# One-hot histogram of 64 by 50 values, squares on ScalarE, and a merged last stage in a four-layer graph network

### Which function is being tuned?

```python
def _layernorm(x, axis=-1, eps=1e-05):
    m = jnp.mean(x, axis=axis, keepdims=True)
    v = jnp.var(x, axis=axis, keepdims=True)
    return (x - m) / jnp.sqrt(v + eps)
...
        deg = jax.ops.segment_sum(jnp.ones((edge_dst.shape[0],), dtype=h.dtype), edge_dst, num_segments=n)
...
        agg = jax.ops.segment_sum(edge_attr, receivers, num_segments=x.shape[0])
        node_inputs = jnp.concatenate([x, agg], axis=-1)
        h = jax.nn.relu(node_inputs @ W1 + b1)
        x_new = h @ W2 + b2
        return x_new
...
    x = _layernorm(x + _L0_gnn_ref(x, src, dst), axis=-1)
    x = _layernorm(x + _L1_gnn_ref(x, edge_index), axis=-1)
    x = _layernorm(x + _L2_gnn_ref(x, edge_index, edge_type_4, L2_gnn_W, L2_gnn_att_vectors, L2_gnn_confounder_probs, L2_gnn_edge_importance, L2_gnn_bias), axis=-1)
    x = _layernorm(x + _L3_gnn_ref(x, edge_attr_128, edge_index, L3_gnn_W1, L3_gnn_b1, L3_gnn_W2, L3_gnn_b2), axis=-1)
```

### Which lines change?

The receiver is split at 64 instead of 128: one-hot arrays of 64 and 50 values for 128 and 25. Behind the sum, the [64, 50] counts are copied to SBUF, and two products with the identity put even columns on partitions 0 to 63 and odd ones on 64 to 127. In three of the kernel's four normalisations, `normalise` is split into `centre`, `square_sums` (ScalarE, five Squares with an accumulated sum, then the root) and `scale_to`; the next group is centred before the last is scaled. The first layer's normalisation keeps the old form. The normalisation behind attention moves into the last stage, group by group ahead of its tiles; its scaling writes X directly, and the second bias is added a group at a time. The last layer's weights are loaded one stage earlier.

```diff
--- before.py
+++ after.py
@@ -305,8 +306,8 @@
...
-                    dve.tensor_scalar(dlo[:], dsts[:], P - 1, None, ALU.bitwise_and).then_inc(split, 1)
-                    dve.tensor_scalar(dhi[:], dsts[:], 7, None, ALU.arith_shift_right).then_inc(split, 1)
+                    dve.tensor_scalar(dlo[:], dsts[:], HALF - 1, None, ALU.bitwise_and).then_inc(split, 1)
+                    dve.tensor_scalar(dhi[:], dsts[:], 6, None, ALU.arith_shift_right).then_inc(split, 1)
                     dve.wait_ge(split, 3)
@@ -358,12 +362,12 @@
...
                             dve.tensor_tensor(
-                                hlo[b][:], iol[0:125, :].unsqueeze(1).to_broadcast([125, HIST_COLS, P]),
-                                dlof[:, cols].unsqueeze(2).to_broadcast([125, HIST_COLS, P]), ALU.is_equal,
+                                hlo[b][:], iol[0:125, 0:HALF].unsqueeze(1).to_broadcast([125, HIST_COLS, HALF]),
+                                dlof[:, cols].unsqueeze(2).to_broadcast([125, HIST_COLS, HALF]), ALU.is_equal,
                             ).then_inc(hot[b], 1)
                             dve.tensor_tensor(
-                                hhi[b][:], iol[0:125, 0:NTILE].unsqueeze(1).to_broadcast([125, HIST_COLS, NTILE]),
-                                dhif[:, cols].unsqueeze(2).to_broadcast([125, HIST_COLS, NTILE]), ALU.is_equal,
+                                hhi[b][:], iol[0:125, 0:2 * NTILE].unsqueeze(1).to_broadcast([125, HIST_COLS, 2 * NTILE]),
+                                dhif[:, cols].unsqueeze(2).to_broadcast([125, HIST_COLS, 2 * NTILE]), ALU.is_equal,
                             ).then_inc(hot[b], 1)
@@ -374,13 +378,15 @@
...
                         dve.wait_ge(counted, 1)
-                        dve.tensor_copy(cnt[:], count_ps[:, 0:NTILE]).then_inc(degrees, 1)
+                        dve.tensor_copy(halved[:], count_ps[0:HALF, 0:2 * NTILE]).then_inc(kept_halves, 1)
+                        dve.wait_ge(joined_halves, 1)
+                        dve.tensor_copy(cnt[:], tile_ps[:, 0:NTILE]).then_inc(degrees, 1)
...
                             for j in range(HIST_COLS):
-                                mm = pe.matmul(count_ps[:, 0:NTILE], hlo[b][:, j, :], hhi[b][:, j, :],
+                                mm = pe.matmul(count_ps[0:HALF, 0:2 * NTILE], hlo[b][:, j, :], hhi[b][:, j, :],
                                                start=False, stop=False, skip_group_check=True)
@@ -395,6 +401,11 @@
...
                         products(0).then_inc(counted, 1)
+                        pe.wait_ge(kept_halves, 1)
+                        for side in range(2):
+                            mm = pe.matmul(tile_ps[HALF * side:HALF * (side + 1), 0:NTILE], ident[0:HALF, 0:HALF],
+                                           halved[:, side:2 * NTILE:2], start=True, stop=True)
+                        mm.then_inc(joined_halves, 1)
@@ -611,6 +622,26 @@
...
             s.link(dve.tensor_tensor(a, a, wide(st[:, 3, :]), ALU.mult))
+
+        def centre(s, dve, g, A, st, centred):
+            a = A[:, cols(g), :]
+            s.link(dve.tensor_reduce(st[:, g, 0, :], a, AX.X, ALU.add))
+            s.link(dve.tensor_scalar(st[:, g, 0, :], st[:, g, 0, :], 1.0 / D, None, ALU.mult))
+            s.link(dve.tensor_tensor(a, a, wide(st[:, g, 0, :]), ALU.subtract))
+            dve.sem_inc(centred, 1)
+
+        def square_sums(act, g, A, squared, st, small, centred, summed_up, std_out, turn):
+            act.wait_ge(centred, turn + 1)
+            for k in range(G):
+                a = act.activation(squared[:, k, :], A[:, g * G + k, :], ACT.Square, accum_out=st[:, g, 1, k:k + 1])
+            a.then_inc(summed_up, 1)
+            act.wait_ge(summed_up, turn + 1)
+            act.activation(st[:, g, 2, :], st[:, g, 1, :], ACT.Sqrt, scale=1.0 / D, bias=small[:, 0:1]).then_inc(std_out, 1)
+
+        def scale_to(s, dve, g, out, A, st, std_out, turn):
+            dve.wait_ge(std_out, turn + 1)
+            s.link(dve.reciprocal(st[:, g, 3, :], st[:, g, 2, :]))
+            s.link(dve.tensor_tensor(out[:, cols(g), :], A[:, cols(g), :], wide(st[:, g, 3, :]), ALU.mult))
@@ -1647,13 +1678,14 @@
...
                 junk = sb("junk", [P, NTILE, D], F32, c2)
-                st = sb("st", [P, 4, G], F32, c2)
+                st = sb("st", [P, NGRP, 4, G], F32, c2)
                 sq = sb("sq", [P, G, D], F32, c2)
+                small = sb("small_term", [P, 1], F32, c2)
                 names = "n2 xo nrm nc lp lm z th f ok y2 xy den c1 c2 t".split()
...
                 V = {n: v[n][:] for n in names}
-                own, roots_in, roots_out, std_in, std_out = (
-                    sem(n, c2) for n in ("own", "roots_in", "roots_out", "std_in", "std_out"))
+                own, roots_in, roots_out, centred, summed_up, std_out = (
+                    sem(n, c2) for n in ("own", "roots_in", "roots_out", "centred", "summed_up", "std_out"))
                 with nc.Block() as block:
@@ -1669,7 +1701,7 @@
...
                         for g in range(NGRP):
-                            roots(act, st, std_in, std_out, g)
+                            square_sums(act, g, X, sq, st, small, centred, summed_up, std_out, g)
@@ -1730,8 +1762,12 @@
...
                         s.need(s.n)
+                        s.link(dve.memset(small[:], LN_EPS))
+                        centre(s, dve, 0, X, st, centred)
                         for g in range(NGRP):
-                            normalise(s, dve, g, X, sq, st, std_in, std_out, g)
+                            if g + 1 < NGRP:
+                                centre(s, dve, g + 1, X, st, centred)
+                            scale_to(s, dve, g, X, X, st, std_out, g)
@@ -2315,6 +2351,10 @@
...
+        Wa = sb("Wa", [P, 2, D])
+        Wb = sb("Wb", [P, D])
+        b1 = sb("b1", [P, 1])
+        b2 = sb("b2", [P, D])
         next_stage()
@@ -2330,6 +2370,7 @@
...
+            last_weights = sem("last_weights", ctx)
             hi = [max(n - CAP, 0) for n in unit_hi]
@@ -2354,6 +2395,10 @@
...
                     clear_last_stage(sp)
+                    sp.dma_start(Wa[:], W1m.rearrange("(a i) o -> i a o", a=2)).then_inc(last_weights, 16)
+                    sp.dma_start(Wb[:], W2m).then_inc(last_weights, 16)
+                    sp.dma_start(b1[:], b1m.rearrange("(d o) -> d o", o=1)).then_inc(last_weights, 16)
+                    sp.dma_start(b2[:], b2m.rearrange("(o d) -> o d", o=1).to_broadcast([P, D])).then_inc(last_weights, 16)
                     with beyond_cap(sp):
@@ -2433,56 +2478,28 @@
...
         with ExitStack() as c1:
-            sq = sb("sq", [P, G, D], F32, c1)
-            st = sb("st", [P, 4, G], F32, c1)
-            own, std_in, std_out = (sem(n, c1) for n in ("own", "std_in", "std_out"))
-            with nc.Block() as block:
-                @block.sync
-                def _(sp):
-                    clear_last_stage(sp)
-
-                @block.scalar
-                def _(act):
-                    for g in range(NGRP):
-                        roots(act, st, std_in, std_out, g)
-
-                @block.vector
-                def _(dve):
-                    s = Steps(dve, own)
-                    for g in range(NGRP):
-                        normalise(s, dve, g, RES, sq, st, std_in, std_out, g)
-                        s.link(dve.tensor_copy(X[:, cols(g), :], RES[:, cols(g), :]))
-
-
-        next_stage()
-        with ExitStack() as c1:
-            Wa = sb("Wa", [P, 2, D], F32, c1)
-            Wb = sb("Wb", [P, D], F32, c1)
-            b1 = sb("b1", [P, 1], F32, c1)
-            b2 = sb("b2", [P, D], F32, c1)
             inT = [sb(f"inT{i}", [P, 2 * D], F32, c1) for i in range(2)]
             hT = [sb(f"hT{i}", [P, D], F32, c1) for i in range(2)]
-            sq = sb("sq", [P, G, D], F32, c1)
-            st = sb("st", [P, 4, G], F32, c1)
+            sq = [sb(f"sq{i}", [P, G, D], F32, c1) for i in range(2)]
+            st = [sb(f"st{i}", [P, NGRP, 4, G], F32, c1) for i in range(2)]
+            small = sb("small_term", [P, 1], F32, c1)
             in_ps = psum("in_ps", [P, 2, 512], c1)
...
             y_ps = psum("y_ps", [P, 2, 512], c1)
-            loaded, own, turned, kept, hidden, active, outed, taken, std_in, std_out, normed = (
-                sem(n, c1) for n in ("loaded", "own", "turned", "kept", "hidden", "active", "outed", "taken", "std_in",
-                                     "std_out", "normed"))
+            own, turned, kept, hidden, active, outed, taken, ready, normed = (
+                sem(n, c1) for n in ("own", "turned", "kept", "hidden", "active", "outed", "taken", "ready", "normed"))
+            centred, summed_up, std_out = ([sem(f"{n}{i}", c1) for i in range(2)] for n in ("centred", "summed_up", "std_out"))
             out_stored = gather_sem("out_stored")
...
                     clear_last_stage(sp)
-                    sp.dma_start(Wa[:], W1m.rearrange("(a i) o -> i a o", a=2)).then_inc(loaded, 16)
```

(61 more changed lines are left out.)

### What did one profiled run look like?

One profiled execution on the slowest core, in us unless ns is written; L12 is line 12 of the kernel. 1 busy time (PEld: TensorE's weight loads), 2 busy tenths in 40 slices (PEclk: granted clock), 3 DMA queues, 4 the chain that ended last, 5 costly groups with the idle time before them and its releaser, 6 DMA issues. The chain is left out here.

```text
span 2586.8 us, 25928 instructions
## 1 busy us (share of the span) xinstructions
PE 871.2 (34%) x4761; PEld 519.6 (20%) x4761; DVE 1680.6 (65%) x5862; ACT 632.7 (24%) x2091; POOL 1305.4 (50%) x1361
## 2 busy tenths in 40 slices
PE   1258888989700110201113411500012422232225
PEld 0123333545400110101012310300011211111114
DVE  7879888455621665747558788644566666766565
ACT  1035555000001443435445421011111111101002
POOL 2001111653047777777777310377577476766603
PEclk9958888999955555555556655955566666666677
DMA  1011111636332242333356610343455557454710
GB/s 41 0 48 64 77 64 67 163 123 194 122 52 68 71 108 71 93 86 89 71 89 109 140 40 25 127 118 105 93 156 156 146 154 134 143 160 134 141 65 26
DMA packets 212896, 254.42 MB, mean 98 GB/s; under 512 B 86865, under 2 KB 172184, under 8 KB 212748
## 3 DMA queue, kind: packets, MB, share of 16 engines
q0 software_dynamic: 45808, 85.38, 16.9%
q1 hardware_dynamic: 141372, 128.19, 16.8%
q10 hardware_dynamic: 25568, 39.33, 4.1%
HBM read 180.81 MB, written 72.01 MB: 98 GB/s over the span
## 5 line engine op out<-in xcount | busy, mean ns | idle before, releaser
L1440 POOL DMA_INDIRECT rank_rows<-m_tab,half_slots x492 | 534.7, 1087 | 231.8 <-issue 178.2
L1285 POOL DMA_INDIRECT pair<-t_tab,slot x492 | 511.0, 1039 | 233.7 <-issue 144.8
L1307 PE MATMUL acc<-wrow,ident 128*128 128x512 f32 x192 | 142.0, 832 | 626.2 <-DVEq L2286 626.2
L746 PE MATMUL sum_ps<-split,adj 128*128 128x384 bf16 x1875 | 342.8, 348 | 29.5 <-DVEq L757 17.1
L1454 PE MATMUL acc<-attr_rows,hot 128*32 128x128 f32 x1000 | 134.8, 379 | 626.5 <-ACT hot L1463 624.1
L1522 DVE TENSOR_TENSOR dot_prod<-rank_rows,X 128x640 f32<-128x640 f32 (+1 forms) x108 | 76.4, 762 | 260.9 <-DMA rank_rows<-m_tab,half_slots 240.6
L1454 PEld LDWEIGHTS acc<-attr_rows,hot 128*32 128x32 f32 x1000 | 110.6, 154 | 650.5 <-ACT hot L1463 630.6
L1476 ACT ACTIVATE dot_prod<-dot_prod 128x128 f32<-128x128 f32 x492 | 144.3, 294 | 380.9 <-DVE dot_prod L1522 380.9
L746 PEld LDWEIGHTS sum_ps<-split,adj 128*128 128x128 bf16 x1875 | 195.0, 104 | 174.3 <-issue 66.6
L1010 DVE TENSOR_SCALAR key_hot<-iota_k,edge_col 128x275 bf16<-128x275 f16 x600 | 182.9, 305 | 0.0
L1485 ACT ACTIVATE O<-O,ab 128x128 f32<-128x128 f32 x492 | 147.5, 387 | 117.7 <-DVEq L1605 117.7
(11 more groups left out here) (379 smaller groups left out, 2184.6 us busy)
## 6 DMA issues: line engine op xcount, KB each, us to landing
adj<-adj_tab SPq DMA_DIRECT2D x42, 800.0 KB, 4.4
attr_rows<-in_edge_attr_dram SPq DMA_DIRECT2D x100, 320.0 KB, 3.7
kept_rows<-keep ACTq DMA_DIRECT2D x50, 640.0 KB
kept<-kept_rows SPq DMA_DIRECT2D x48, 640.0 KB, 4.4
adj_tab<-adj SPq DMA_DIRECT2D x25, 800.0 KB, 3.3
rank_rows<-m_tab,half_slots POOLq DMA_INDIRECT x492
pair<-t_tab,slot POOLq DMA_INDIRECT x492
kept_scores<-small ACTq DMA_DIRECT2D x50, 40.0 KB
```

What stands on the lines that cost most here:

```text
L746: mm = pe.matmul(out, lhs[:, h, :], split[:, h].rearrange("p a d -> p (a d)"), start=h == 0, stop=h == NTILE - 1)
L1285: pool.indirect_dma_start(rows[q][:, k, :], None, table, bass.IndirectOffsetOnAxis(ap=slot[q][:, k:k + 1], axis=0)).then_inc(rows_in[q], 16)
L1307: pe.matmul(acc[:, 0:4 * P].rearrange("p (k d) -> p k d", k=4), ident[:], rows[:, 0:4, 0:D], start=start, stop=False, skip_group_check=True)
L1440: pool.indirect_dma_start(rows[q][:, k, :], None, m_tab, bass.IndirectOffsetOnAxis(ap=slot[q // 2][:, k // G, at_k:at_k + 1], axis=0)).the ...
```

### How long did it take before?

| | |
|---|---|
| time, median of 3 (lowest to highest) | 2589.7 us (2584.97 to 2592.51) |
| the profiled execution: time, span | 2588.68 us, 2586.8 us |
| VectorE busy | 1680.6 us (65%) |
| GpSimd busy | 1305.4 us (50%) |
| TensorE busy | 871.2 us (34%) |
| ScalarE busy | 632.7 us (24%) |
| granted TensorE clock, mean | 0.676 of full speed |
| one-hot arrays built | 19.7 to 101.9 us |
| normalisation in the second layer | 1582.7 to 1608.4 us |
| normalisation behind attention | 2488.7 to 2517.1 us |
| last stage, first tile to last scaling | 2522.4 to 2576.2 us |

### What was predicted before the run?

VectorE was taken to set the pace where the change acts. Histogram -14.5 us, second layer's norm -9.5 us, last stage -16 us with 1.5 us back: about -39 us, hence 2551 us, range 2542 to 2568 us.

### Faster or slower?

Run time went down by 1.3%.

The changed kernel takes 2555.5 us (median of 4, 2554.4 to 2558.2), the kernel before beside it 2591.1 us (2585.0 to 2594.1). The ratio is 0.9868, 95% interval 0.9856 to 0.988: 35.6 us less, 1.3%. The page differs little: VectorE is busy 1631.0 us in place of 1680.6, ScalarE 656.4 in place of 632.7, and the mean granted clock of TensorE is 0.673 in place of 0.676.

The account below looks back on a forecast made before the run.

Parts of the forecast that it names:

- The histogram: First stage: halving the first one-hot and doubling the second gives 3.35 us a chunk for 4.29; 14.5 us saved in all.
- GpSimd's overlap: In the histogram: the stretch in which GpSimd's two passes slow VectorE stays as it was; no saving counted.
- The second layer's norm: Middle normalisation: square and sum go to ScalarE, VectorE keeps about 3.1 us of 5.1 a group; 9.5 us saved.
- The strongest way to a slower kernel: Square and Sqrt share no ScalarE table: two 1.28 us loads in each of 15 groups, 2598 us; slower given 0.02.
- The end of the kernel: Merged last stage: 77 to 79 us where 94 us stood, 16 us saved, 1.5 us back for earlier DMA issues.
- VectorE's path through the merged stage: Last stage: 8 us to start, 15 for each of three groups, 7 for each of the last two; about 66 us.
- TensorE's clock: Last stage: TensorE at 1.2 GHz would cost a few of the microseconds saved; not put into the sum.
- The stores: End of the last stage: GpSimd's stores of the last two groups queue behind one another, done after 77 to 79 us.
- Loading the weights a stage earlier: Ahead of the last stage: four more DMA issues take 1.5 us of the saving back.

### Why was the prediction right, and where one term was mis-sized?

The change gains 35.6 us because it takes work off VectorE in three places where VectorE sets the pace, and the savings add up. Put back alone, the old histogram costs 15.0 us, the old form of the second layer's norm 9.9 us, and the old stages at the end 9.8 us: 34.7 us together. The forecast was 39 us less, 2551 us with a range of 2542 to 2568; 2555.5 us was measured. The total came nearer to the forecast than its terms did: the three gave 16.0, 8.2 and 7.6 us between the two profiled executions, 31.8 us in place of 38.5, and stretches that the change does not touch were 2.4 us shorter by chance.

**The histogram: 14.5 us were forecast, 15.0 measured with that part undone (16.0 between the two traces).** The step was to scale each pass by its elements, half of the first and twice the second. The two passes took 1.81 and 1.45 us where 1.74 and 1.6 were expected, in place of 3.48 and 0.81; a pass of twice the elements took less than twice the time. That GpSimd's overlap would stay was right: 12.1 us were lost to it in both kernels.

**The second layer's norm: 9.5 us were forecast, 8.2 measured in its stretch.** Five accumulated squares 0.29 us apart hid behind VectorE's centring, as the price taken from another stage's row of the same form said. The missing microsecond is the root's table: its load of 1.28 us used to run ahead of the work and now stands behind the first squares, where VectorE waits 1.26 us for it. The page "ScalarE: Activation LUTs" of the Trainium skill, section "What ACT_TABLE_LOAD costs", gives about 1.28 us for the load and 2.66 us for a switch with its drain. The first figure agrees; of the second nothing shows here, as the root begins within 0.01 us of the load's end and the load 0.1 us behind the last square.

**The strongest way to a slower kernel did not come.** It was that Square and Sqrt need two tables, with a pair of loads in each of 15 groups. The trace has two loads in all the squares and roots, one for each stage.

**The end of the kernel: 14.5 us were forecast, 7.6 measured between the traces (8.9 with that part undone). This is the term that was mis-sized**, in VectorE's path and in the weights; the stores follow from the first.

- VectorE's path through the merged stage was counted as 66 us: 8 to start, 15 for each of the first three groups of tiles, 7 for each of the last two. It took 71 us: 7.3 to start, 14.0, 15.5 and 16.4 us for the first three, 9.9 and 8.2 us for the last two. The last two are where the 5 us lie. Their count left 1 to 2 us for waits, and VectorE waited 3.0 us for tiles in the fourth group and 1.5 us in the fifth, and 0.8 us for the last root.
- That the first three groups came out as counted is in part luck, as TensorE's clock was named as a possible loss and not put into the sum. TensorE now pauses 7.65 and 9.02 us ahead of the second and third group, where it paused 3.8 us, and starts again at 1.2 GHz: the granted clock was 0.65 and 0.61 of full speed in these two phases, for 0.83 and 0.84 before. In the first four groups eight of the tiles came 1.17 to 1.99 us behind the one before, where 0.88 us is the pace at 2.4 GHz: 5.9 us more in all. As an estimate that is the most that the clock cost between these tiles: in the same time ScalarE ran 1.8 us of squares for the group that was done, which would have held some of them anyway. With the squares back on VectorE the tiles of one group still came 1.71, 1.71 and 1.30 us apart, so that pace is TensorE's. No run changed the clock alone.
- The stores were expected done after 77 to 79 us; it was 83.6 us. The queueing itself was sized rightly: a group's last scaling comes one group late, GpSimd needs 1.28 us a store, and the tail from the last scaling to the end grew from 11.5 to 16.9 us. With each group scaled right behind its centring the tail was back at 11.5 us. That kernel took 6.0 us more all the same (3.4 us in its last stage with border and tail), since VectorE then waited 2.0 us for ScalarE's squares in each of five groups. The 5 us too many came from VectorE's path in front.
- Loading the weights a stage earlier was to cost 1.5 us. The border grew by 3.2 us: 1.3 us because the last load still had not landed, the rest in the border itself. With the loads moved to the attention stage the border was 1.9 us shorter.

**What in the last stage earns the gain the forecast left open, and a guess between the runs was wrong.** With VectorE waiting 24 us for tiles I took ScalarE's squares for worthless there and the merge for the cause. With the squares back on VectorE in the merged stage the kernel took 2566.9 us, 11.4 us more, and its last stages were 3 us longer than the old ones that they replaced. So without the squares on ScalarE the merged stage gains nothing: it takes away a stage border, a copy and a wait for weights, and gives it back in the late stores (5.4 us), the longer border (3.2 us) and TensorE's slow starts. Whether the merge adds anything to the squares stays open, as the squares in the two old stages were not run; in the second layer's norm, five groups of the same form, they gained 8.2 us with no merge.

### What carries over to other kernels?

Price a pass on another engine by a row of the same form elsewhere in the same trace; here 0.29 us for an accumulated square held to the hundredth. When a pipeline is put in groups, look at what the faster or more bunched engine does to the others: behind a pause of 7.65 us TensorE ran at 1.2 GHz, and a result released one group late left the store queue ten issues behind. Cut both traces at the same instructions and compare stretches: effects of 1 to 5 us were plain there, while stretches that no change touched moved the total by as much.

### What did the runs show of the hardware?

Where a two-input pass of VectorE met one of GpSimd's it took 6.0 us longer, whether it was 3.48, 1.81, 1.45 or 0.81 us alone. GpSimd's own passes took 7.15 and 7.54 us in the changed kernel and 6.42 and 6.46 us in the kernel before. All four ended 6.2 us behind the start of the VectorE pass that they held up; what they took beyond that, 0.97 and 1.36 us for 0.24 and 0.29, they spent beside the VectorE pass before it. So the traces read as if each engine waits for the other's pass to end, in both directions. Square ran from the table that was loaded before the square root's and from that of the square root, with no load of its own. A root with a bias from memory took 0.30 us on 5 columns, the one without it 0.21 us.
